# The head of a self-attention stage: the first sequence normalised by itself, and both roots in one power

### What is the reference?

```python
def _layernorm(x, axis=-1, eps=1e-05):
    m = jnp.mean(x, axis=axis, keepdims=True)
    v = jnp.var(x, axis=axis, keepdims=True)
    return (x - m) / jnp.sqrt(v + eps)

def rmsnorm(x, w, eps=EPS):
    var = jnp.mean(x * x, axis=-1, keepdims=True)
    return x * jax.lax.rsqrt(var + eps) * w
...
residual = x                    # x is the layernormed state, z in the kernel
h = rmsnorm(x, ln_w)
q, k, v = h @ wq, h @ wk, h @ wv
q, k = apply_rope(q, cos, sin), apply_rope(k, cos, sin)
...                             # causal softmax attention over 16 heads
x = o @ wo + residual
```

### Which lines change?

VectorE now makes, out of a variance, both values whose roots are needed: the variance with epsilon, and the mean square of the normalised row (variance over variance with epsilon, by a reciprocal) with epsilon. GpSimd raises both to the power -0.5 in one instruction. The first sequence goes through this alone, and its z, hn and turn come ahead of the statistics of the other seven; the roots of those seven are one power of 14 values a partition. The statistics of sequences 1 to 4 stand between hn and the split of the first turned tile; those of 5 to 7, the four steps and the seven rows of z stand between that split and the weight splits of chunks 3 and 5. The row ln_w is loaded in the stage before, and ScalarE rounds chunk 3 behind the first turned tile instead of ahead of it.

```diff
@@ wkv stage, sync
                 sp.dma_start(k.ident[:, :], io["ident"]).then_inc(const_in, 16)
+                sp.dma_start(k.ln_w[:, :], io["ln_w"]).then_inc(const_in, 16)
@@ wkv stage, tensor
-                pe.wait_ge(const_in, 16)
+                pe.wait_ge(const_in, 32)
@@ attention stage, sync and scalar
-                sp.dma_start(ln_w[:, :], io["ln_w"]).then_inc(consts_in, 16)
-                round_w(EARLY)
-                act.wait_ge(consts_in, 64)
...
-                        for i in ((4, 5, 6), (7,), (8,), (9,))[g]:
+                        for i in ((3, 4, 5, 6), (7,), (8,), (9,))[g]:
@@ attention stage, gpsimd
-                eps4 = k.eps[:, 0:1].to_broadcast([P, HB])
-                pool.memset(power[:, :], -0.5).then_inc(power_set, 1)
+                pool.memset(power[:, :, :], -0.5).then_inc(power_set, 1)
                 pool.wait_ge(power_set, 1)
-                for h in range(2):
-                    part = slice(HB * h, HB * (h + 1))
-                    pool.wait_ge(var_done, HB * (h + 1))
-                    steps = ((var_eps, mv[:, part, 1], eps4, ALU.add), (rstd, var_eps[:, part], power[:, :], ALU.pow),
-                             (mean_sq, mv[:, part, 1], rstd[:, part], ALU.mult), (mean_sq, mean_sq[:, part], rstd[:, part], ALU.mult),
-                             (mean_sq, mean_sq[:, part], eps4, ALU.add), (rrms, mean_sq[:, part], power[:, :], ALU.pow))
-                    for n, (out, x, y, op) in enumerate(steps):
-                        pool.tensor_tensor(out[:, part], x, y, op).then_inc(norm_step, 1)
-                        pool.wait_ge(norm_step, len(steps) * h + n + 1)
+                for n, part in enumerate((slice(0, 1), slice(1, B))):
+                    pool.wait_ge(norm_step, 4 * (n + 1))
+                    pool.tensor_tensor(roots[:, :, part], squares_eps[:, :, part], power[:, :, part], ALU.pow).then_inc(roots_done, 1)
@@ attention stage, vector
-                for h in range(2):
-                    for b in range(HB * h, HB * (h + 1)):
+                steps = [0]
+
+                def then(t):
+
+                    t.then_inc(norm_step, 1)
+                    steps[0] += 1
+                    dve.wait_ge(norm_step, steps[0])
+
+                def moments(b0, b1):
+                    for b in range(b0, b1):
                         dve.bn_stats(stats[:, b, :], k.x1[:, b, :]).then_inc(stats_done, 1)
-                    for b in range(HB * h, HB * (h + 1)):
+
+                def spreads(b0, b1):
+
+                    part = slice(b0, b1)
+                    for b in range(b0, b1):
                         dve.wait_ge(stats_done, b + 1)
                         dve.bn_aggr(mv[:, b, :], stats[:, b, :]).then_inc(var_done, 1)
-
-                def normalise_half(h):
-                    dve.wait_ge(norm_step, 6 * h + 2)
-                    for b in range(HB * h, HB * (h + 1)):
-                        dve.tensor_scalar(k.z[:, b, :], k.x1[:, b, :], mv[:, b, 0:1], rstd[:, b:b + 1],
+                    dve.wait_ge(var_done, b1)
+                    then(dve.tensor_scalar(squares_eps[:, 0, part], mv[:, part, 1], LN_EPS, None, ALU.add))
+                    then(dve.reciprocal(var_inv[:, part], squares_eps[:, 0, part]))
+                    then(dve.tensor_tensor(mean_sq[:, part], mv[:, part, 1], var_inv[:, part], ALU.mult))
+                    dve.tensor_scalar(squares_eps[:, 1, part], mean_sq[:, part], LN_EPS, None, ALU.add).then_inc(norm_step, 1)
+                    steps[0] += 1
+
+                def rows(n, b0, b1):
+
+                    dve.wait_ge(roots_done, n + 1)
+                    for b in range(b0, b1):
+                        dve.tensor_scalar(k.z[:, b, :], k.x1[:, b, :], mv[:, b, 0:1], roots[:, 0, b:b + 1],
                                           ALU.subtract, ALU.mult).then_inc(z_done, 1)
+                    dve.wait_ge(z_done, b1)
...
-                normalise_half(0)
-                dve.wait_ge(norm_step, 6)
-                dve.wait_ge(z_done, 1)
+                moments(0, 1)
+                spreads(0, 1)
+                rows(0, 0, 1)
                 scale_h(0, 0)
-                normalise_half(1)
-                dve.wait_ge(norm_step, 12)
-                dve.wait_ge(z_done, B)
-                dve.wait_ge(consts_in, 64)
+                moments(1, HB + 1)
...
                         of_sequence(split_h, it + 1, 1 - par)
                         if isinstance(it, int) and it < 0:
+                            moments(HB + 1, B)
+                            spreads(1, B)
+                            rows(1, 1, B)
+                            dve.wait_ge(consts_in, 48)
                             split_w(3)
                             split_w(5)
```

More of the change, by code:

```diff
@@ L404, in attention_stage @@
         stats, mv = m.sb("b_stats", [P, B, 6]), m.sb("b_mean_var", [P, B, 2])
-        var_eps, rstd = m.sb("b_var_eps", [P, B]), m.sb("b_rstd", [P, B])
-        mean_sq, rrms = m.sb("b_mean_sq", [P, B]), m.sb("b_rrms", [P, B])
-        power = m.sb("b_power", [P, HB])
+        var_inv, mean_sq = m.sb("b_var_inv", [P, B]), m.sb("b_mean_sq", [P, B])
+        squares_eps, roots = m.sb("b_squares_eps", [P, 2, B]), m.sb("b_roots", [P, 2, B])
+        power = m.sb("b_power", [P, 2, B])
         stage = [m.sb(f"w_stage{i}", [P, CHUNK]) for i in range(STAGES)]
@@ L411, in attention_stage @@
         w_lo = k.w0_lo + [m.sb(f"b_w_lo{i}", [P, CHUNK], f32r) for i in range(EARLY, CHUNKS)]
-        ln_w = m.sb("ln_w", [P, CB])
         rope = m.sb("rope", [P, 4, HD0])
@@ L442, in attention_stage @@
         w_hi_done, w_lo_done = s("w_hi"), [s(f"w_lo{i}") for i in range(CHUNKS)]
-        stats_done, var_done, power_set, norm_step, z_done = s("stats"), s("var"), s("power_set"), s("norm_step"), s("z")
+        stats_done, var_done, power_set, norm_step, roots_done, z_done = (
+            s("stats"), s("var"), s("power_set"), s("norm_step"), s("roots"), s("z"))
         hn_done, hT_made, hT_hi_done, hT_lo_done = s("hn"), s("hT_made"), s("hT_hi"), s("hT_lo")
@@ L515, in round_h @@
                     for c in range(CB):
-                        act.activation(hT_hi[:, c, :], turn_ps[:, c, :], ACT.Copy, scale=ln_w[:, c:c + 1]).then_inc(hT_hi_done, 1)
+                        act.activation(hT_hi[:, c, :], turn_ps[:, c, :], ACT.Copy, scale=k.ln_w[:, c:c + 1]).then_inc(hT_hi_done, 1)
                 def rT_copy(f, par, j):
@@ L592, in project @@
                         if c == 0:
-                            pe.wait_ge(consts_in, 64)
+                            pe.wait_ge(consts_in, 48)
                         if c >= EARLY:
@@ L731, in scale_h @@
                     wait_past(dve, hT_made, f)
-                    dve.tensor_scalar(hn[:, :], k.z[:, bass.ds(f, 1), :], rrms[:, bass.ds(f, 1)], None,
+                    dve.tensor_scalar(hn[:, :], k.z[:, bass.ds(f, 1), :], roots[:, 1, bass.ds(f, 1)], None,
                                       ALU.mult).then_inc(hn_done, 1)
@@ L737, in split_h @@
                     for c in range(CB):
-                        dve.scalar_tensor_tensor(hT_lo[:, c, :], turn_ps[:, c, :], ln_w[:, c:c + 1], hT_hi[:, c, :].bitcast(fp32),
+                        dve.scalar_tensor_tensor(hT_lo[:, c, :], turn_ps[:, c, :], k.ln_w[:, c:c + 1], hT_hi[:, c, :].bitcast(fp32),
                                                  ALU.mult, ALU.subtract).then_inc(hT_lo_done, 1)
@@ L1999, in early @@
     def early(self, m):
+        self.ln_w = m.sb("ln_w", [P, CB])
         self.w0_hi = [m.sb(f"w0_hi{i}", [P, CHUNK], f32r) for i in range(EARLY)]
```

### What does the profiler show before the change?

How to read it: one execution, slowest core, us unless ns; L and a number is a source line. 1 busy time by engine, 2 the same in 40 slices (tenths; PEclk the granted TensorE clock), 3 DMA queues, 4 the chain that set the end, 5 groups by cost and what they waited for, 6 DMA issues and landing times. The chain is left out here.

```text
span 959.8 us, 17014 instructions
## 1 busy us (share of the span) xinstructions
PE 787.7 (82%) x5267; PEld 708.9 (74%) x5267; DVE 636.3 (66%) x1242; ACT 429.1 (45%) x1009; POOL 442.7 (46%) x407
## 2 busy tenths in 40 slices
PE   4316899999996519999999997059976899999996
PEld 3114788888885419999999996038865788888886
DVE  7995575665654509999999996656766644444444
ACT  4904555555553125555555553157863222222220
POOL 0064753443443265656565663831223355555554
PEclk9756999999999559999999998558986999999999
DMA  5014000000001555777777771300001111111111
GB/s 183 0 33 139 1 1 1 0 0 0 0 0 40 213 202 160 223 200 217 212 210 214 207 218 31 109 1 1 0 1 46 38 45 49 49 44 49 41 35 44
DMA packets 43764, 78.21 MB, mean 81 GB/s; under 512 B 6224, under 2 KB 23760, under 8 KB 43728
## 3 DMA queue, kind: packets, MB, share of 16 engines
q1 hardware_dynamic: 37280, 68.98, 24.1%
q10 hardware_dynamic: 4912, 4.59, 1.4%
q0 software_dynamic: 1536, 4.20, 1.3%
HBM read 66.74 MB, written 11.01 MB: 81 GB/s over the span
## 5 line engine op out<-in xcount | busy, mean ns | idle before, releaser
L84 POOL TENSOR_TENSOR c_w_lo<-c_w,c_w_hi 128x512 fp32r<-128x512 f32 x105 | 139.0, 1325 | 98.5 <-ACT c_w_hi L968 97.2
L91 PE MATMUL gu_ps<-xT_hi,c_w_hi 128*128 128x256 f32 x420 | 121.4, 289 | 1.4 <-DVE xT_lo L84 1.4
L92 PE MATMUL gu_ps<-xT_lo,c_w_hi 128*128 128x256 f32 x420 | 120.0, 286 | 0.0
L93 PE MATMUL gu_ps<-xT_hi,c_w_lo 128*128 128x256 f32 x420 | 120.0, 286 | 0.0
L84 DVE TENSOR_TENSOR c_w_lo<-c_w,c_w_hi 128x256 fp32r<-128x256 f32 x105 | 101.2, 964 | 3.1 <-ACT c_w_hi L968 3.1
L1905 DVE TENSOR_TENSOR e_gated<-e_ring,e_silu 128x512 f32<-128x512 f32 x48 | 33.1, 691 | 104.0 <-PE e_ring L93 103.9
L1744 ACT ACTIVATE e_silu<-e_ring 128x512 f32<-128x512 f32 x48 | 28.7, 599 | 146.1 <-PE e_ring L93 146.1
L84 POOL TENSOR_TENSOR e_h_lo<-e_hid,e_h_hi 128x512 fp32r<-128x512 f32 x48 | 63.0, 1313 | 64.5 <-DVE e_h_hi L1970 64.5
L968 ACT ACTIVATE c_w_hi<-c_w 128x768 fp32r<-128x768 f32 x105 | 88.0, 840 | 9.1 <-ACT ys L977 9.1
L91 PEld LDWEIGHTS gu_ps<-xT_hi,c_w_hi 128*128 128x128 f32 x420 | 81.9, 195 | 1.8 <-DVE xT_lo L84 1.8
L988 ACT ACTIVATE silu<-gu_ps 128x256 f32<-128x256 f32 x105 | 40.1, 382 | 95.5 <-PE gu_ps L93 95.5
(11 more groups left out here) (298 smaller groups left out, 2335.2 us busy)
## 6 DMA issues: line engine op xcount, KB each, us to landing
c_w<-in_pack SPq DMA_DIRECT2D x105, 384.0 KB, 3.6
up_in<-in_up SPq DMA_DIRECT2D x24, 256.0 KB, 2.6
x_slots<-zeros SPq DMA_DIRECT2D x4, 960.0 KB, 7.9
xs<-x_slots SPq DMA_DIRECT2D x15, 256.0 KB, 3.4
y_slots<-ys ACTq DMA_DIRECT2D x15, 256.0 KB, 3.7
down_in<-in_down SPq DMA_DIRECT2D x24, 128.0 KB, 2.0
w_stage<-in_wo SPq DMA_DIRECT2D x4, 512.0 KB, 4.3
x<-in_x SPq DMA_DIRECT2D x2, 512.0 KB, 4.9
```

Of the source, the lines that this page charges most:

```text
L84: return eng.tensor_tensor(out, x, high.bitcast(fp32), ALU.subtract)
L91: pe.matmul(out, sh, mh, start=first, stop=False, skip_group_check=True)
L92: pe.matmul(out, sh, ml, start=False, stop=False, skip_group_check=True)
L93: return pe.matmul(out, sl, mh, start=False, stop=last, skip_group_check=True)
```

### How long did it take before?

| what | value |
|---|---|
| time, median of 3 runs | 961.45 us (961.13 to 964.0) |
| profiled execution | 961.58 us, span 959.8 us |
| busy: PE, DVE, ACT, POOL | 787.7, 636.3, 429.1, 442.7 us |
| granted clock, mean | 0.899 |
| first and last start of b_stats on DVE | 67.5 and 70.1 us, 8 of them, median 408 ns |
| b_mean_var on DVE, 8 of them | median 148 ns |
| DVE idle before hn, second half of z, first hT_lo | 0.58, 0.98, 0.57 us, each until POOL |
| DVE, one value a partition: TENSOR_SCALAR (L1924) | 153 ns |
| DVE, four values a partition: RECIPROCAL (L767) | 178 ns |

### Faster or slower?

Run time stayed within half a per cent, up by 0.41%.

The changed kernel takes 966.41 us (median of 20 runs, 964.13 to 969.72) against 962.38 us before (20 runs, 957.54 to 965.6): a ratio of 1.0041, 95% interval 1.003 to 1.0052, or 3.9 us more by that ratio. A profile shows one execution out of this spread: 961.58 us before, 967.3 us after.

A forecast was written before the change was run, and what follows sets the result against it. VectorE was taken to set the time at the attention stage's head: about 2.1 us of waits removed, but the 14-value power and held rows put the rotary product 4 us late, with little slack behind; 964.9 us, range 962.0 to 966.8.

The forecast's parts named there:

- VectorE's queue ahead of the first rotary product: Head of the attention stage: VectorE's work and waits there would start that product near 85 us, 4 us late.
- transposing the first sequence earlier buys nothing: Head of the stage: TensorE's first projections, already ready earlier, gain nothing unless VectorE also reaches the rotary product sooner.
- the first scaled row: Head of the stage: the first hn, which ended at 73.06 us, should end near 71.0.
- the power grows with its values: GpSimd's power of 14 values, ahead of the seven rows: estimated 2.6 us, from 1.01 for four and 1.65 for eight.
- The first sequence's power: GpSimd's power for the one row ahead of the first z and hn: about 1.0 us.
- GpSimd's split would fall on the rows: GpSimd's weight split, released as the power ends, excludes VectorE's rows: some 2.4 us, where 1.6 was lost before.
- no slack or loss behind it: After the rotary product: little there has slack to absorb its 4 us delay; no further loss was named.

### Why was the prediction right, and where its sum was off?

The prediction said slower, 964.9 us against 961.45, because VectorE's queue ahead of the first rotary product becomes longer by about 4 us. That is what happened: the changed kernel takes 1.0041 times the time of before (1.003 to 1.0052), 3.9 us more, and in the trace the first rotary product starts at 84.25 us in place of 80.98.

- **The main cause** is the two waits that VectorE takes in its queue ahead of that product: 2.71 us for one power of 14 values on GpSimd, in which it has nothing else to do, and 2.0 us more in the seven rows of z behind it, the first of which stands still while GpSimd splits a weight chunk (2433 ns in place of 400). With GpSimd's split moved behind the first rotations the rows took 2.35 us in place of 4.37, and the ratio fell from 1.0041 to 1.0016 (1.0002 to 1.003). With the power cut into two of 7 values besides, the wait fell to 1.60 us and the ratio to 0.9994 (0.9978 to 1.0009). With the rows alone moved behind the first two rotary products, all else as changed, the ratio was 1.0002 (0.9983 to 1.0021), so neither the moved load of ln_w nor ScalarE's later rounding of a chunk carries the loss.
- **That transposing the first sequence earlier buys nothing** by itself agrees with the runs. In the changed kernel the first scaled row is ready 2.56 us sooner and TensorE's first projections end at 78 us, but TensorE then idles 8.86 us until the rotation, which hangs on VectorE. With the rows of z moved behind the rotary products the early transposition stood as it was, and no gain clear of the noise came of it (0.9983 to 1.0021).
- **That the power grows with its values** was right: the prediction put 14 values at 2.6 us, from 1.01 us for 4 and 1.65 for 8, and they took 2.60. The first sequence's power, of 2 values, was put at 1.0 us and took 0.71; that is most of the half us by which the first scaled row came ahead of the forecast (70.5 us, not 71.0).
- **That GpSimd's split would fall on the rows** was right, and its size a little high: 2.4 us forecast, 2.0 measured. The Trainium skill, "GPSIMD Engine Reference", section Specifications, says that GpSimd shares its SBUF interfaces with VectorE, with contention against VectorE instructions that read two SBUF inputs or run in a two-port mode. The trace agrees for the weight splits, which read two: with VectorE's split first, the power beside it took 3.52 us in place of 2.60. For the rows, which read one tile and two values a partition, the trace shows the holding and not the mode.
- **What the sum left out** is TensorE's clock. It had the rotary product 4 us late and no slack or loss behind it. In the profiled execution the product is 3.27 us late and another 1.56 us are lost by the first transposes of probabilities: from 101.7 to 104.7 us TensorE's matmuls run at 1.2 GHz (0.63 us each), where before they ran at 2.4 (0.39). Together that is more than the 3.9 us between the timed runs, so not every execution need lose the 1.56. That the forecast of 3.45 us lies so near the 3.9 is then in part luck: the late start was put too high, and a loss behind it was left out.
- **How much of the loss passes through that clock is open.** With TensorE's first projection held back to 80.55 us, right ahead of the rotation's transposes, and VectorE's queue unchanged, the ratio was 1.0022 (1.0006 to 1.0039). Its interval overlaps with that of the changed kernel, and its one trace, which still has the low stretch, is of its longest execution (969.64 us, median 964.92). Why the clock falls in the changed kernel and not in that of before, in which TensorE idles the same 2.31 us just ahead of the same transposes, is not known either.

### What carries over to other kernels?

Before pulling a first tile ahead, find the engine whose queue feeds the next join, and count everything that queue holds up to it: work put between the early tile and the join costs as much as it ever did. One wide slow instruction in place of two narrow ones releases all its readers at its end; where the first reader needs half of it, cut it, first half first. And look at what another engine's queue does at the moment of that release: here its next instruction stood against the very rows that it had released, and moving it into a gap cost nothing.

### What did the runs show of the hardware?

- GpSimd's power at the head of this stage: 0.71 us for 2 values a partition, 1.49 for 7, 2.60 for 14, some 0.16 us for each value more, whether they belong to one root or two. It is not the price everywhere: two powers of 2 values in a later stage of the kernel before took 0.89 and 1.19 us.
- Rows of z beside a power of GpSimd are not held (7 rows in 2.35 us beside the second power of 7, itself 1.49 us), while beside GpSimd's split of 1024 elements the first one stood still until the split's end. Beside GpSimd's two rotations (1.25 and 1.31 us) the seven rows took 4.16 us, the longest of them 1353 ns. The same engine pair can be harmless or exclusive, by the instruction.
- TensorE's clock can fall back to 1.2 GHz well behind a late start: in the changed kernel and with the projection held, both with the rotary product near 84.3 us, it did so at about 101.5 us for some 3 us, and in none of the four profiled kernels with an earlier product. Each is one execution.
